# Audio tower on one core: earlier first embeddings, a tabled threshold search, and expert rows in halves

## What was changed

The first group's embeddings and norm are put between the last two parts of x, the products of the ratios go from GpSimd to VectorE, and half of the phase corrections lie in the later half of `h`. In the search, the three masks are tensors of their own, and the candidates for each of the four outcomes are formed while TensorE counts; the outcome's flags then select them. The first expert's low one-hots are one operation. Each expert's output is weighted and scattered in two halves.

```diff
-START = [("first", 0), ("first", 3), ("first", 2), ("first", 1), ("magnitudes", 3), ("emb", 0), ("col1", 0),
-         ("qk", 0), ("qk", 1), ("qk", 2), ("qk", 3), ("next", 0), ("next", 2), ("next", 1), ("hid", 0),
-         ("v", 1), ("half phases", 2), ("half phases", 3), ("v", 0), ("next", 3), ("relu next", 0),
-         ("hid", 1), ("relu next", 1), ("hid", 2), ("hid", 3), ("emb", 1)]
+FIRST = [("first", 0), ("first", 3), ("first", 2), ("first", 1), ("magnitudes", 2), ("emb", 0)]
+START = [("columns", 3), ("half phases", 1), ("col1", 0), ("real imaginary", 3), ("qk", 0),
+         ("qk", 1), ("qk", 2), ("qk", 3), ("next", 0), ("next", 2), ("next", 1), ("half phases", 2),
+         ("magnitudes", 3), ("hid", 0), ("v", 1), ("v", 0), ("next", 3), ("relu next", 0), ("hid", 1),
+         ("relu next", 1), ("hid", 2), ("hid", 3), ("half phases", 3), ("emb", 1)]
...
# GpSimd
-            for i in range(PARTS):
-                if i + 1 == PARTS:
-                    power()
-                g.wait_ge(sems["den_ok"], i + 1)
-                g.tensor_tensor(f_ang[:, i * 1024:(i + 1) * 1024], im[i % 2][:, :], den[:, :], ALU.mult)\
-                    .then_inc(sems["ratio_ok"], 1)
+            power()
...
             def scatter(e, p, first=False):
-                g.wait_ge(sems["y_ok"], e + 1)
+                g.wait_ge(sems["y_ok"], e * 2 + 1)
...
                 for s in range(CT):
+                    if s == CT // 2:
+                        g.wait_ge(sems["y_ok"], e * 2 + 2)
+                        g.sem_inc(sems["pool_held"], 1)
...
# TensorE
+            for _ in range(PARTS - 1):
+                spectrum()
             t_.wait_ge(sems["w1_in"], 16 * 7)
+            attention_round(-1, 1, FIRST)
+            spectrum()
             attention_round(-1, 1, START)
...
+                for k, mask in enumerate(masks):
+                    t_.wait_ge(sems["cnt_in"], n + (k + 1))
+                    rows = o[:, k * E * JB:(k + 1) * E * JB].rearrange("p (r j) -> p r j", j=JB)
+                    for j in range(0, NT, JB):
+                        last = mm(rows, ones[:, :], mask[:, :, j:j + JB], start=(j == 0), stop=(j + JB == NT))
...
+                    if s + 1 == CT // 2:
+                        last.then_inc(sems["out_half"], 1)
...
# VectorE, the start (squares(i) and ratios(i) are the two halves of phases(i); ratios ends with f_ang = im * 1/den)
-            for i in range(PARTS):
-                phases(i)
+            squares(0)
+            fold(2)
+            ratios(0)
+            squares(1)
+            features((0, 1))
+            fold(3)
+            ratios(1)
+            squares(2)
+            v.wait_ge(sems["tok_w_in"], 16 * 5)
+            embeddings(jobs["emb", 0], 0)
+            first_norm(0)
+            ratios(2)
+            features((2, 3))
+            squares(3)
...
             largest(0, [jobs["next", 0], jobs["next", 1]])
             thresholds(0)
-            features(range(G - 4, G))
+            features((4, 5))
             settle(0, True)
+            ratios(3)
             largest(1, [jobs["next", 2], jobs["next", 3]])
             thresholds(1)
+            features((6, 7))
             settle(1, True)
...
# VectorE, the search
             def two_bits():
                 v.drain()
-                v.tensor_tensor(thr_c[:, :, :], thr[:, :].unsqueeze(1).to_broadcast([P, 3, E]), step_i[:, :, :],
-                                ALU.bitwise_or)
-                v.drain()
-                v.tensor_tensor(met[:, :, :].rearrange("p (k e) j -> p k e j", e=E),
...
+                for k in range(3):
+                    v.tensor_tensor(met[k][:, :, :], pr[:, :, :],
+                                    nexts[:, k + 1, :].bitcast(f32).unsqueeze(2).to_broadcast([P, E, NT]), ALU.is_ge)\
+                        .then_inc(sems["cnt_in"], 1)
+                v.tensor_tensor(outcome[:, :, :, :], nexts[:, :, :].unsqueeze(1).to_broadcast([P, 4, 4, E]),
+                                steps4[:, :, :].unsqueeze(2).to_broadcast([P, 4, 4, E]), ALU.bitwise_or)
+                v.drain()
+                v.tensor_copy(chosen[:, :, 0, :], outcome[:, :, 0, :])
+                v.tensor_scalar(steps4[:, :, :], steps4[:, :, :], 2, None, ALU.logical_shift_right)
                 filled(c.job(0))
                 add_up(c24[:, :, :].rearrange("p k e -> p (k e)"), 3 * E)
                 v.drain()
...
+                v.scalar_tensor_tensor(chosen[:, :, 1:4, :].bitcast(f32).rearrange("p m n e -> p m (n e)"),
+                                       c24[:, :, :].rearrange("p n e -> p (n e)").unsqueeze(1).to_broadcast([P, 4, 3 * E]),
+                                       float(CAP), outcome[:, :, 1:4, :].bitcast(f32).rearrange("p m n e -> p m (n e)"),
+                                       ALU.is_ge, ALU.mult)
+                v.drain()
+                v.tensor_reduce(nexts[:, :, :].bitcast(f32), chosen[:, :, :, :].bitcast(f32)
+                                .rearrange("p m n e -> p m e n"), AX.X, ALU.max)
...
# VectorE, the experts
+                if first:
+                    v.tensor_tensor(lo_hot[:, :, :], iota_b[:, :].unsqueeze(1).to_broadcast([P, NT, P]),
+                                    lo_e[:, :].unsqueeze(2).to_broadcast([P, NT, P]), ALU.is_equal)
+                for j in range(0 if first else NT):
                     v.tensor_scalar(lo_hot[:, j, :], iota_b[:, :], lo_e[:, j:j + 1], None, ALU.is_equal)
...
+                for half in range(2):
+                    if half == 0:
+                        v.wait_ge(sems["out_half"], e + 1)
+                        v.sem_inc(sems["held"], 1)
+                    else:
+                        filled(job)
+                        v.sem_inc(sems["held"], 1)
+                    s0, s1 = half * CT // 2, (half + 1) * CT // 2
+                    o3 = ps[3][:, s0 * D:s1 * D].rearrange("p (s d) -> p s d", d=D)
+                    v.tensor_tensor(o3, o3, eb2[p][:, :].unsqueeze(1).to_broadcast([P, CT // 2, D]), ALU.add)
+                    v.drain()
+                    weigh = v.tensor_tensor(y[p][:, s0:s1, :], o3,
+                                            w[:, s0:s1].unsqueeze(2).to_broadcast([P, CT // 2, D]), ALU.mult)
+                    if half == 1:
+                        free(job, weigh)
+                        v.sem_inc(sems["ew_used"], 1)
+                    v.drain().then_inc(sems["y_ok"], 1)
```

More of the change, by code:

```diff
@@ L72 @@
         ("relu next", 1), ("emb", 1)]
-NO_JOB = ("mix", "relu", "relu next", "magnitudes", "half phases")
+NO_JOB = ("mix", "relu", "relu next", "columns", "real imaginary", "magnitudes", "half phases")
 BEFORE = ("hid", "emb", "col1", "qk", "v", "next", "relu next")
 AFTER = (("out", 1), ("col2", 0), ("logit", 0))
-START = [("first", 0), ("first", 3), ("first", 2), ("first", 1), ("magnitudes", 3), ("emb", 0), ("col1", 0),
-         ("qk", 0), ("qk", 1), ("qk", 2), ("qk", 3), ("next", 0), ("next", 2), ("next", 1), ("hid", 0),
-         ("v", 1), ("half phases", 2), ("half phases", 3), ("v", 0), ("next", 3), ("relu next", 0),
-         ("hid", 1), ("relu next", 1), ("hid", 2), ("hid", 3), ("emb", 1)]
+FIRST = [("first", 0), ("first", 3), ("first", 2), ("first", 1), ("magnitudes", 2), ("emb", 0)]
[3 more added lines that the diff above has]
+         ("relu next", 1), ("hid", 2), ("hid", 3), ("half phases", 3), ("emb", 1)]
 END = [("out", 1), ("col2", 0), ("logit", 0)]
@@ L215, in audio_tower @@
         f_ang = cut([BINS, NTOK])
-        f_cor = cut([BINS, NTOK])
+        f_cor = cut([BINS, NTOK // 2])
         w1m = sb("w1m", [BINS, HID])
@@ L228, in audio_tower @@
         h = sb("h", [P, NT, D])
+        late = h[0:BINS, NT // 2:NT, :].rearrange("p j d -> p (j d)")
+        f_cor = [src[:, i * 1024:(i + 1) * 1024] for src in (f_cor, late) for i in range(2)]
         hid = sb("hid", [P, MT, 512])
@@ L278, in audio_tower @@
         BITS = 30
[L279 to L282, removed]
         c24 = sb("c24", [P, 3, E])
@@ L301, in audio_tower @@
         iota_p = sb("iota_p", [P, 1])
-        met = cut([P, 3 * E, NT], bf16)
+        met = [cut([P, E, NT], bf16) for k in range(3)]
+        outcome = cut([P, 4, 4, E], i32)
+        chosen = cut([P, 4, 4, E], i32)
+        nexts = cut([P, 4, E], i32)
+        steps4 = cut([P, 4, E], i32)
         vals = cut([P, E, NT, 5])
@@ L336, in audio_tower @@
                  "re_ok", "im_ok", "sq_ok", "msq_ok",
-                 "mag_ok", "den_ok", "ratio_ok", "atan_ok", "feat_ok", "ve_ok", "rstd_ok", "xn_ok",
+                 "mag_ok", "ratio_ok", "atan_ok", "feat_ok", "ve_ok", "rstd_ok", "xn_ok",
                  "xn2_ok", "relu_ok", "tau_ok", "more_ok", "anymore_ok", "rows_out",
@@ L340, in audio_tower @@
                  "rest_ok", "vals_ok", "cnt_in", "rk_in", "hot_ok",
-                 "slots_ok", "ew_in0", "ew_in1", "xg_in0", "xg_in1", "xg_used", "y_ok", "y_out", "y_free", "ew_used"]
```

(96 more changed lines are left out.)

## The program it belongs to

```python
# tokens: pad 750 to 800, patches of 200 -> 4096 tokens
fr = jnp.fft.rfft(xp, axis=-1)                               # 101 bins
feats = jnp.concatenate([jnp.abs(fr), jnp.angle(fr)], axis=-1)
h = gelu(feats @ w1 + b1) @ w2 + b2                          # 202 -> 808 -> 128; h is (16, 256, 128)
# attention: 8 heads of 64, sparsemax for softmax
z = layernorm(h)
h = h + (sparsemax(q @ k.T * 64**-0.5) @ v) @ W_out + b_out
# experts: each of 8 chooses its 1024 tokens
z = layernorm(h).reshape(4096, 128)
probs = softmax(z @ Wr, axis=0)
vals, idx = top_k(probs.T, 1024)
out_e = gelu(z[idx] @ W1 + b1) @ W2 + b2                     # 128 -> 512 -> 128
h = h + zeros.at[idx].add(vals[..., None] * out_e)
```

## The kernel as it stood

| what | value |
|---|---|
| measured time, median | 937.27 us |
| the profiled execution's own time | 943.18 us |
| its span | 941.4 us |
| busy: TensorE, VectorE, ScalarE, GpSimd | 72%, 65%, 48%, 23% |
| one trip of the threshold search (from 652.91 to 656.10) | 3.19 us |
| first gather issued at | 717.82 us |
| first, last scatter instruction issued at | 760.02, 935.59 us |
| one gather, one scatter instruction with its gap, typically | 1.25, 1.86 us |

### Its profile

The page is one execution under the profiler, slowest core; times in us unless marked ns, Lnnn a source line. Parts: engine busy times, 40 slices in busy tenths (PEclk is TensorE's granted clock), DMA queues, the critical chain, the costliest instruction groups (busy, mean ns, idle before and its releaser), DMA issues.

```text
span 941.4 us, 12887 instructions
## 1 busy us (share of the span) xinstructions
PE 682.3 (72%) x3940; PEld 449.2 (48%) x3940; DVE 614.2 (65%) x2230; ACT 456.1 (48%) x663; POOL 214.3 (23%) x216
## 2 busy tenths in 40 slices
PE   5566959768996988399999998762221897667880
PEld 3234445345564564166575665441110565445660
DVE  2897568777977867697979879855668553423110
ACT  3773648437765756277778677752000331221310
POOL 1111100001000001001010010001003668888876
PEclk9878979978997998799999998885555897788895
DMA  5200000000000000000000000005000133443433
GB/s 153 77 0 1 0 2 1 2 2 13 1 2 12 1 2 12 1 2 13 1 2 13 2 13 2 13 1 151 0 0 20 43 52 67 68 68 65 68 34 28
DMA packets 34858, 23.72 MB, mean 25 GB/s; under 512 B 8246, under 2 KB 31366, under 8 KB 34768
## 3 DMA queue, kind: packets, MB, share of 16 engines
q0 software_dynamic: 11264, 8.40, 6.6%
q1 hardware_dynamic: 23292, 14.28, 5.4%
q10 hardware_dynamic: 212, 0.08, 0.0%
HBM read 14.36 MB, written 8.39 MB: 24 GB/s over the span
## 4 chain that ended last, share of the span: by engine, by line
DVE 30%; PE 29%; issue 12%; ACT 7%; POOL 7%; another core or an unknown queue 5%; DVEq 5%; DMA 2%; ACTq 1%; POOLq 0%; SPq 0%
DVE back L1043 7%; DVE top L1046 5%; PE ps L930 5%; DVE top L1036 4%; POOL out_dram L513 4%; PE ps L740 3%; PE ps L758 3%; PE ps L916 3%; PE ps L785 3%; PE ps L834 2%; PE ps L808 2%; PE ps L818 2%; ACT back L543 2%; DVE front L1236 2%
## 5 line engine op out<-in xcount | busy, mean ns | idle before, releaser
L543 ACT ACTIVATE front<-ps 128x1024 f32<-128x1024 f32 x128 | 127.8, 1026 | 41.0 <-PE ps L785 18.6
L635 ACT ACTIVATE front<-front,minus_tau 128x256 f32<-128x256 f32 x256 | 108.8, 499 | 66.1 <-DVE minus_tau L1125 65.0
L543 ACT ACTIVATE back<-ps 128x1024 f32<-128x1024 f32 x72 | 73.8, 1025 | 90.8 <-issue 74.0
L818 PE MATMUL ps<-ident,front 128*128 128x128 f32 x512 | 77.1, 300 | 52.0 <-ACTq L637 24.2
L513 POOL DMA_INDIRECT out_dram<-back x64 | 103.0, 1609 | 29.7 <-issue 18.3
L449 POOL CROSS_LANE_REDUCE more_all<-more 128x3 int32<-128x3 f32 x32 | 14.7, 460 | 410.7 <-DVEq L1062 410.7
L1043 DVE MATCH_REPLACE8 back<-top,front 128x256 f32<-128x256 f32 x256 | 101.4, 415 | 0.0
L818 PEld LDWEIGHTS ps<-ident,front 128*128 128x128 f32 x512 | 65.3, 155 | 74.8 <-ACTq L637 40.0
L1036 DVE MAX8 top<-front 128x8 f32<-128x256 f32 x256 | 86.8, 413 | 19.7 <-ACT front L543 10.8
L543 ACT ACTIVATE back<-ps,back 128x1024 f32<-128x1024 f32 x32 | 35.4, 1114 | 125.3 <-PE ps L916 57.3
L1046 DVE MAX8 top<-back 128x8 f32<-128x256 f32 x256 | 86.8, 413 | 2.4
(11 more groups left out here) (167 smaller groups left out, 1023.7 us busy)
## 6 DMA issues: line engine op xcount, KB each, us to landing
back<-in_L_ffn_W_dram SPq DMA_DIRECT2D x16, 256.0 KB
front<-in_x_dram SPq DMA_DIRECT2D x4, 750.0 KB, 4.4
rows<-xn SPq DMA_DIRECT2D x8, 256.0 KB, 2.5
out_dram<-h SPq DMA_DIRECT2D x1, 2048.0 KB, 9.6
back<-rows,back POOLq DMA_INDIRECT x64
out_dram<-back POOLq DMA_INDIRECT x64
wqkv<-in_L_attn_W_qkv_dram SPq DMA_DIRECT2D x1, 768.0 KB, 6.0
back<-in_L_ffn_b_dram SPq DMA_DIRECT2D x8, 64.0 KB
```

What stands on the lines that cost most here:

```text
L543: a.activation(dst, ps[s][:, 0:cols], func, **kw).then_inc(sems[f"free{s}"], 1)
L635: a.activation(prob[n % 2][:, r, :], sc[n][:, r, :], ACT.Relu, bias=minus_tau[:, n // 2, n % 2 * 4 + r:n % 2 * 4 + r + 1])
L818: last = nc.tensor.transpose(o[:, a_ * 512 + jb * SEQ + it * P:a_ * 512 + jb * SEQ + (it + 1) * P], prob[n % 2][:, 2 * a_ + it, jb * P:(jb ...
```

## Timing with the edit

The edit saved 2.3% of the run time.

| what | before | after |
|---|---|---|
| measured time, median | 937.5 us | 916.19 us |
| its range | 936.76 to 940.51 us | 915.71 to 920.34 us |
| ratio, with its 95% interval | | 0.9771 (0.9744 to 0.9797) |
| the profiled execution's own time | 943.18 us | 916.4 us |
| its span | 941.4 us | 914.3 us |

The kernel is 21.3 us faster. The profiled execution of before was itself 5 to 6 us above its median, so the two spans differ by more (27.1 us) than the change is worth. Where that excess lies is shown in the part on the halves.

What follows compares the result with a forecast made beforehand. Three stretches had their own bounds: VectorE's order at the start, the chain of each search trip, GpSimd's full queue from its first scatter. Together 17.5 us off 937.3; 920 us predicted, 912.5 to 927.5 in 8 of 10 cases.

Steps and rivals of the forecast that it cites:

- the three places of gain: Start, threshold search with the one-hots, and expert stage: together 17.5 us off 937.3 us.
- The start: Start, paced by VectorE's order: second group's embeddings at about 133 us, 6 us gained, the least certain term.
- the first group's lead in the layout by engine: Start: with the first group's embeddings and norm made earlier, its query and key products start about 13 us sooner.
- The last ratios: Start: the last part's ratios, about 10 us on VectorE, come ahead of the second search for the largest.
- The four products: Start: VectorE takes over four multiplications from GpSimd, about 1.2 us each, counted against the gain.
- The search: Threshold search: each of 15 trips, 3.19 us before, gets net 0.35 us shorter, 5 us in all.
- the one-hots: Ahead of the first gather: first expert's low one-hots as one operation of 4096 elements save about 0.9 us.
- The halves: Expert stage: first scatter starts at about 754.3 instead of 760.02 us, later ones keep their spacing: 5.7 us.

## Looking back

### Why the prediction came out right, and where its terms were off

The kernel went from 937.5 to 916.19 us; 920 us was forecast, with 912.5 to 927.5 as the range. The direction and the three places of gain were right. The sum came close because one term was too small and two were too large; that these misses partly cancel is luck.

**The start was forecast at 6 us and is the main cause, with some 11 to 13 us.** The mechanism was right: the first group's embeddings and norm ahead of the last part of x, so that VectorE's waits are filled (that for the first scores fell from 9.04 to 1.27 us). With the new start alone the kernel took 927.86 us against 938.81 us, though with a spread of 8.6 us. In its trace the attention ended 12.7 us earlier than in kernels with the old start (632.57 for 645.3 us). The whole change without the start's share, that is 21.3 us less the 4.6 us of the search alone and the 4.15 us of the halves alone, leaves 12.6 us. With nothing but the first group's place put back, the whole change rose from 916.19 to 935.64 us, and VectorE again waited 8.68 us for the embeddings and 14.93 us for the first scores.

What was mis-sized was the first group's lead in the layout by engine. The forecast had the query and key products about 13 us sooner and the second group's embeddings at 133 us, 6 us sooner. The products came 22.2 us sooner (69.59 for 91.77 us) and those embeddings at 122.73 us, 16.2 us sooner. Nearly all of the lead is there when VectorE takes the first group's embeddings, at 62.31 instead of 85.27 us; in two other kernels with the new place it did so at 63.76 and 64.04 us, and with only the place put back at 84.83 us. From there to the first search for the largest it takes 21.3 us after and 21.1 us before. Behind that search the forecast held: it gave back 7 us of the lead up to the second group's embeddings, and 6.5 us were given back. Why the lead was put at only 13 us is not known.

The clock has little part in it. Before, TensorE came to the 16 query and key matmuls after a wait of 5.48 us for the norm; the granted clock was 0.50 from 90 to 95 us, its lower level of 1.2 GHz, and they took 9.23 us. After, the clock was 1.00 (2.4 GHz) from 62 to 84 us and they took 7.4 us (1.98 and 5.42 us), but with a wait of 1.27 us between them for ScalarE. So they were done 8.7 us after their start: 0.5 us gained.

**The last ratios were counted only as 10 us of VectorE's work in the way of the second search.** Their place also decides who waits for whom. Moved ahead of the first search, with all else of the change kept, they cost 8.0 us (924.2 us). VectorE then waits 4.53 us for the magnitudes that the ratios need. And the first thresholds come later: ScalarE waits 21.06 us for them, where it was 7.13 us, with the second group's hidden layer behind them in its order, TensorE waits 21.56 us, and VectorE 3.53 us for the embeddings. No more than 4 us had been expected, since VectorE's work in all is the same; that was wrong.

The two choices are not separate gains either. The old start with the new search and the halves would take about 928.5 us, an estimate by the parts (937.2 less 4.6 and 4.15 us) and not a run. Against it, the new place with the ratios ahead of the first search gains some 4 us (924.2 us). The old place with the ratios put off loses some 7 us: 935.64 us, with the second group's embeddings at 145.49 us, later than in the kernel before. Both together gain some 12 us (916.19 us). So the first group's new place is what gains, and most of what it gives comes only with the ratios put off.

**The four products were counted against the start at about 1.2 us each: right as a price, but nothing was set against it, and in all they cost nothing.** With the products alone moved, the kernel took 937.77 us, ratio 0.9995 (0.9977 to 1.0012). The VectorE operation that had run beside GpSimd's product fell from 3.20 to 1.23 us. It had ended at 43.99 us, 1.08 us behind GpSimd's product. The Trainium skill, "GPSIMD Engine Reference", section "Specifications", says that GpSimd shares its SBUF interfaces with VectorE and contends with VectorE instructions that have two SBUF inputs. The trace agrees: both operands of that operation lie in SBUF, and with GpSimd idle it is 1.97 us shorter.

**The search was forecast at 5 us and the one-hots at 0.9 us; the two together gave 4.6 us.** The single trip was priced well: 0.35 us forecast, 0.37 us found (3.19 to 2.82 us), and the one-hots went from 5.29 us for 32 operations to 4.43 us for one. The miss is that not all trips are like it, and that nothing was taken off for what stands around them. Over all 15 the saving is 0.30 us a trip (3.20 to 2.90 us), 1.1 us less in all. Then 0.25 us more is spent before the first comparison and 0.35 us more behind the last trip. From the end of the attention to the first gather the kernel with these parts alone needs 67.3 us where the old search needs 72.0 us.

**The halves were forecast at 5.7 us and gave 4.15 us (2.7 to 5.6).** Weighting and scattering each expert's rows in halves was to bring the first scatter forward and leave the rest as it is. The mechanism held: the first scatter follows the last gather at once, and every later one keeps its spacing. From first to last scatter instruction it is 174.51 us after and 174.49 us with the halves alone, against 174.40 us with whole rows in the kernel that had only its products moved. The term was read from one profiled run of the kernel before whose wait of 6.10 us was not typical. There the first expert's 64 output matmuls took 10.4 us instead of 7.41 us; in another kernel with the old weighting the wait was 3.56 us. From the first gather to the first scatter, halves save 3.2 us (38.76 to 35.57 us). A profiled time of 943.18 us beside a median of 937.27 us was the warning: a term read from that run had to be taken with less than its full size.

**Not settled:** why the new start alone spread from 922.7 to 931.3 us, why the output matmuls had gaps in the profiled run of before, and what makes up the 1.6 us between the sum of the three parts' medians (10.95, 4.6 and 4.15 us) and the whole (21.3 us).

### What to carry to other kernels

When work is moved on an engine that is rarely idle, its total does not change; ask which result the other engines' fixed orders hang on, and make that first. Here one call of 10 us in another place moved 8 us: VectorE came to it 4.5 us before its input was there, and the second group's hidden layer stood behind the first thresholds on ScalarE. Where a queue is full to the end, as GpSimd's is from its first scatter on, only the moment it starts counts, and half of the data is enough to start it.

Before a wait is priced from a profile, compare that execution's own time with the median; if it is longer, part of the wait may be its own.

### What the runs showed of the hardware

An fp32 VectorE operation of 101x1024 with two SBUF inputs took 3.20 us while GpSimd ran a product of the same size in 2.66 us, and 1.23 us with GpSimd idle; VectorE does GpSimd's product itself in 1.23 us.

An indirect transfer occupies GpSimd for 0.95 us as a gather and 1.55 us as an adding scatter, each with 0.30 us behind it. At the end, where no gathers lie between two experts' scatters, GpSimd still waits 2.58 and 2.63 us. By the kernel it waits there for the transfers before them to land, as the rows are weighted by then (the last at 874.22 and 889.88 us):

```profile
878.28 1.55 POOL L514 DMA_INDIRECT out_dram<-back  x1 [2.58 <-issue]
...
895.48 1.55 POOL L514 DMA_INDIRECT out_dram<-back  x1 [2.63 <-issue]
```

The Trainium skill, "DMA: Bandwidth & Descriptors", section "Anatomy of one DMA — SWDGE (gpsimd) path", puts the fixed cost of a DMA that GpSimd issues at about 2.0 us, most of it the confirmation that the last byte has landed. The two waits are of that order; no run here splits them.
